# Clearing the cls-key tile on the engines instead of by a 4 MB transfer, in the attention stages of a small vision transformer

### What is the reference?

```python
def reference(...):
    h = _L0_tok_ref(x, L0_tok_learnable_weights)
    h = jnp.concatenate([jnp.broadcast_to(cls_tok, ...), h], axis=1)      # (16, 257, 256)
    h = h + _L0_attn_ref(_layernorm(h), Wq, Wk, Wv, Wo)                   # rope, 16 heads, 4 kv heads
    h = h + _L0_ffn_ref(_layernorm(h), ...)                               # 4 experts, top 2
    h = h + _L1_attn_ref(_layernorm(h), W_kqv, b_kqv, W_proj, b_proj, slopes)
    h = h + _L1_ffn_ref(_layernorm(h), w_gate, w_up, w_down)
    return h

# of _L1_attn_ref
    bias = slopes[:, None, None] * jnp.tril(rel)
    bias = jnp.where(j > i, NEG_INF, bias)
    attn = jax.nn.softmax(attn + bias[None], axis=-1)
```

### Which lines change?

`ZK` and the transfer from it are gone. GpSimd clears the second half of `KBA` (8 of 16 images) in its step n = -2, and VectorE the first half in its step n = -1, after the cls rounding. In `at1` the bias chain (six small operations that make `AH` and `AL`) moves from VectorE to GpSimd, where it stands behind the cls rounding and ahead of the next gathers; `AUG` is no longer a copy of the constant key rows but is cleared by GpSimd, and the constant rows are added when `KS` is written. The identity is loaded with the other first constants, under one semaphore.

```diff
-        ZK = s.sb("ZK", [P, NPAIR * P], F16)
...
-        firsts_ = [(RAW[:], w.rearrange("(k p) f -> p k f", p=P)), (ROWQ[:], stack_q), (ROWK[:], stack_k)]
+        firsts_ = [(ID[:], ident), (RAW[:], w.rearrange("(k p) f -> p k f", p=P)), (ROWQ[:], stack_q), (ROWK[:], stack_k)]
...
-            sp.dma_start(ID[:], ident).then_inc(id_in, 16)
...
-                sp.wait_ge(bias_step, 8)
+                sp.wait_ge(k_zero, 1)
+                sp.wait_ge(bias_step, 6)
...
-            sp.wait_ge(zk, 1)
-            sp.dma_start(KBA[:].rearrange("p b q c -> p b (q c)"), ZK[:].rearrange("p (b c) -> p b c", b=1).broadcast_to([P, B, NPAIR * P])).then_inc(kba_zero, 16)
...
                 cls_expert_rows()
                 expert_rows(0)
+                pool.memset(AUG[:], 0.0).then_inc(k_zero, 1)
...
-            pool.wait_ge(id_in, 16)
+            pool.wait_ge(f_in, NFIRST)
             pool.tensor_copy(IDH[:], ID[:]).then_inc(idh, 1)
             pool.wait_ge(xc1, 2)
             pool.tensor_tensor(XLC[:], XFC[:], XHC[:], ALU.subtract).then_inc(xc2, 1)
+            if causal:
+                steps = [0]
+
+                def link(ins):
+                    steps[0] += 1
+                    ins.then_inc(bias_step, 1)
+                    pool.wait_ge(bias_step, steps[0])
+                for par in range(2):
+                    link(pool.tensor_scalar(AF[:, par], POS[0:NPAIR], SLC[:, par:par + 1], None, ALU.mult))
+                    link(pool.tensor_copy(AH[:, par], AF[:, par]))
+                    link(pool.tensor_tensor(AL[:, par], AF[:, par], AH[:, par], ALU.subtract))
+
             def clear_keys():
 
                 if not causal:
                     pool.memset(QBA[:], 0.0).then_inc(k_zero, 1)
+                pool.memset(KBA[:, B // 2:], 0.0).then_inc(k_zero, 1)
...
-                link(nc.vector.memset(AUG[:, :, KEY:KEY + 1], 0.0))
-                link(nc.vector.tensor_copy(AUG[:, :, 0:KEY], ROWK[:].rearrange("p (a t) -> p a t", a=1).broadcast_to([P, NPAIR, KEY])))
-                for par in range(2):
-                    link(nc.vector.tensor_scalar(AF[:, par], POS[0:NPAIR], SLC[:, par:par + 1], None, ALU.mult))
-                    link(nc.vector.tensor_copy(AH[:, par], AF[:, par]))
-                    link(nc.vector.tensor_tensor(AL[:, par], AF[:, par], AH[:, par], ALU.subtract))
...
             def key_rows(k):
+                rows = ROWK[:].rearrange("p (a t) -> p a t", a=1).broadcast_to([P, KP, KEY])
                 if causal:
                     dve.wait_ge(aug_in, 64)
-                    nc.vector.tensor_copy(KS[:, k], AUG[:, :, 0:KEY]).then_inc(stacks, 1)
+                    nc.vector.tensor_tensor(KS[:, k], AUG[:, :, 0:KEY], rows, ALU.add).then_inc(stacks, 1)
...
                 nc.vector.tensor_tensor(CKL[:], CK_[:], CKH[:], ALU.subtract).then_inc(setup, 1)
+                nc.vector.memset(KBA[:, 0:B // 2], 0.0).then_inc(setup, 1)
                 nc.vector.memset(KBC[:], 0.0).then_inc(setup, 1)
...
-                if not causal:
-                    dve.wait_ge(k_zero, 1)
-                dve.wait_ge(kba_zero, 16)
-                dve.wait_ge(setup, SETUP_C + (4 if causal else 5))
+                dve.wait_ge(k_zero, 2)
+                dve.wait_ge(setup, SETUP_C + (5 if causal else 6))
...
                 if n == -3:
-                    nc.vector.memset(ZK[:], 0.0).then_inc(zk, 1)
                     if causal:
-                        bias_rows()
                         experts_in(-1)
```

More of the change, by code:

```diff
@@ L691, in attention @@
             scale = s.sem("inverse_deviations")
-        id_in = s.sem("identity_in")
         f_in = s.sem("first_consts_in")
         c_in = s.sem("const_in")
-        k_zero = s.sem("cls_queries_cleared")
-        zk = s.sem("zero_row_written")
-        kba_zero = s.sem("cls_keys_cleared")
+        k_zero = s.sem("cls_keys_cleared")
         one = s.sem("ones_written")
@@ L1581, in query_rows @@
                     nc.vector.memset(QS[:, k], 0.0).then_inc(stacks, 1)
[L1583 to L1591, removed]
-                link(nc.vector.memset(AUG[:, :, KEY:KEY + 1], 0.0))
-                link(nc.vector.tensor_copy(AUG[:, :, 0:KEY], ROWK[:].rearrange("p (a t) -> p a t", a=1).broadcast_to([P, NPAIR, KEY])))
-                for par in range(2):
-                    link(nc.vector.tensor_scalar(AF[:, par], POS[0:NPAIR], SLC[:, par:par + 1], None, ALU.mult))
-                    link(nc.vector.tensor_copy(AH[:, par], AF[:, par]))
-                    link(nc.vector.tensor_tensor(AL[:, par], AF[:, par], AH[:, par], ALU.subtract))
             def key_rows(k):
+                rows = ROWK[:].rearrange("p (a t) -> p a t", a=1).broadcast_to([P, KP, KEY])
                 if causal:
                     dve.wait_ge(aug_in, 64)
-                    nc.vector.tensor_copy(KS[:, k], AUG[:, :, 0:KEY]).then_inc(stacks, 1)
+                    nc.vector.tensor_tensor(KS[:, k], AUG[:, :, 0:KEY], rows, ALU.add).then_inc(stacks, 1)
                 else:
-                    nc.vector.tensor_copy(KS[:, k], ROWK[:].rearrange("p (a t) -> p a t", a=1).broadcast_to([P, KP, KEY])).then_inc(stacks, 1)
+                    nc.vector.tensor_copy(KS[:, k], rows).then_inc(stacks, 1)
             def cls_columns():
```

### Where does the old version spend its time?

The page is one execution under the profiler, slowest core; times in us unless marked ns, Lnnn a source line. Parts: engine busy times, 40 slices in busy tenths (PEclk is TensorE's granted clock), DMA queues, the critical chain, the costliest instruction groups (busy, mean ns, idle before and its releaser), DMA issues. The chain is left out here.

```text
span 2166.4 us, 49002 instructions
## 1 busy us (share of the span) xinstructions
PE 1731.6 (80%) x17458; PEld 1301.7 (60%) x17475; DVE 1227.9 (57%) x2481; ACT 1036.9 (48%) x1558; POOL 511.2 (24%) x516
## 2 busy tenths in 40 slices
PE   8999927999996710599999999994499999943663
PEld 6888824666654610488888888883355656521442
DVE  5888846777874252133333333334677877528774
ACT  6776624666663122133333333332266666434774
POOL 3333312222220048300000000002534343102552
PEclk9999957999999555699999999997599999966998
DMA  9400040111110135111001001003322222110002
GB/s 283 152 2 2 2 148 25 34 29 34 29 34 4 44 127 183 59 33 36 29 29 39 29 29 39 29 25 111 103 64 71 68 65 63 36 60 0 0 0 78
DMA packets 113207, 120.64 MB, mean 56 GB/s; under 512 B 15504, under 2 KB 101024, under 8 KB 112800
## 3 DMA queue, kind: packets, MB, share of 16 engines
q1 hardware_dynamic: 106784, 101.71, 14.9%
q0 software_dynamic: 6272, 16.85, 2.5%
HBM read 56.03 MB, written 31.53 MB: 40 GB/s over the span
## 5 line engine op out<-in xcount | busy, mean ns | idle before, releaser
L1715 DVE TENSOR_REDUCE at_MX<-at_BANKS 128x4 f32<-128x1024 f32 (+1 forms) x224 | 267.8, 1220 | 103.1 <-PE at_BANKS L1293 102.8
L1069 ACT ACTIVATE at_PT<-at_BANKS 128x1024 f32<-128x1024 f32 (+1 forms) x256 | 227.1, 916 | 162.5 <-PE at_BANKS L1326 159.8
L2292 DVE SCALAR_TENSOR_TENSOR moe_XN<-moe_P,moe_XN 128x512 f32<-128x512 f32 x144 | 99.6, 691 | 360.3 <-PE moe_P L2156 360.3
L2072 ACT ACTIVATE moe_XN<-moe_P 128x512 f32<-128x512 f32 x144 | 86.0, 597 | 324.9 <-PE moe_P L2156 324.9
L2169 PE MATMUL moe_PY<-moe_W2H,moe_XN 128*128 x1152 | 201.8, 274 | 2.3 <-DVE moe_XN L2296 2.3
L2156 PE MATMUL moe_P<-moe_XN,moe_W1H 128*128 128x256 f16 x1152 | 197.7, 274 | 3.2 <-DVE moe_XN L2285 1.5
L2156 PE MATMUL moe_P<-moe_XN,moe_W3H 128*128 128x256 f16 x1152 | 197.4, 273 | 0.0
L2169 PE MATMUL moe_PY<-moe_W2L,moe_XN 128*128 x576 | 157.7, 274 | 0.0
L2156 PE MATMUL moe_P<-moe_XN,moe_W1L 128*128 128x256 f16 x576 | 157.6, 274 | 0.0
L2156 PE MATMUL moe_P<-moe_XN,moe_W3L 128*128 128x256 f16 x576 | 157.4, 273 | 0.0
L870 POOL DMA_INDIRECT at_YG<-moe_ys,SLOTI x2 | 1.7, 852 | 605.2 <-POOLq L66 604.9
(11 more groups left out here) (391 smaller groups left out, 4224.2 us busy)
## 6 DMA issues: line engine op xcount, KB each, us to landing
tok_X<-in_x SPq DMA_DIRECT2D x48, 256.0 KB, 3.8
moe_RAW<-in_w SPq DMA_DIRECT2D x12, 1024.0 KB, 6.2
moe_xs<-tok_ZERO SPq DMA_DIRECT2D x36, 256.0 KB, 2.8
moe_XG<-moe_xs SPq DMA_DIRECT2D x36, 256.0 KB, 2.8
moe_ys<-moe_YB SPq DMA_DIRECT2D x36, 256.0 KB, 2.2
at_KBA<-at_ZK SPq DMA_DIRECT2D x2, 4096.0 KB, 17.7
at_QS<-at_RH SPq DMA_DIRECT2D x128, 32.0 KB
at_QS<-at_RH SPq DMA_DIRECT2D x64, 64.0 KB
```

The costliest lines, as they stand in the source:

```text
L1069: nc.scalar.activation(PT[:, p % 4, :, 0:w_], slots.at(f"T{p}")[:, :, 0:w_], ACT.Exp, scale=SCALE).then_inc(pt, 1)
L1715: nc.vector.tensor_reduce(out, src, AX.X, ALU.max).then_inc(mx, 1)
L2072: nc.scalar.activation(SG[:, fp % 2], P13[:, fp % 2], ACT.Silu, scale=1.0 / WS).then_inc(sg, 1)
L2292: nc.vector.scalar_tensor_tensor(out=GF[:, fp % 2], in0=P13[:, 2 + fp % 2], scalar=1.0 / WS, in1=SG[:, fp % 2], op0=ALU.mult, op1=ALU.mult ...
```

### What were the times without the change?

| | us |
|---|---|
| median of 3 runs | 2168.3 |
| the runs | 2157.11 to 2168.73 |
| the profiled execution's own time | 2168.3 |
| its span | 2166.4 |
| PE busy | 1731.6 (80%) |
| DVE busy | 1227.9 (57%) |
| ACT busy | 1036.9 (48%) |
| POOL busy | 511.2 (24%) |

### Faster or slower?

The kernel now needs 0.61% more time.

| | before | after |
|---|---|---|
| median | 2164.48 us | 2177.0 us |
| range | 2157.11 to 2168.73 | 2172.82 to 2184.31 |
| span of the profiled execution | 2166.4 | 2177.0 |
| VectorE busy | 1227.9 | 1244.9 |
| GpSimd busy | 511.2 | 531.5 |

The ratio is 1.0061 with a 95% interval of 1.0045 to 1.0077: slower by 0.6%, about 13 us. (The median of before is now that of 10 runs; it was 2168.3 us from 3.)

The account below looks back on a forecast made before the run. Set-up in both attention stages was taken as bounded by dependencies, not TensorE; -4 us in the first and net -3 in the second sum to -7, from 2168.3 to 2161.0 us, range 2154.0 to 2168.0.

Parts of the forecast that it names:

- the 4 MB transfer delays what is issued behind it: Both attention stages: the KBA clear takes 17.7 us to land; behind it, stage one's 4 KB of cls values takes 10.8 us.
- The query-stack copies of stage one, forecast 5 us earlier: Stage one: SyncE no longer waits for the 4 MB landing, so the copies start about 5 us earlier than 309.41.
- GpSimd's clear takes 6.8 to 7.6 us and fills idle time: Stage one: clearing 8,192 elements a partition, eight times a 0.95 us clear, nearly fills GpSimd's idle time before its 302.37 addition.
- Stage one, forecast 4 us shorter: First attention stage: TensorE starts the scores of the first image some 4 us earlier, counted as -4.
- that half: Stage one: VectorE's clear takes 3.6 us and moves the filling of KBA to about 319.5, ending last instead of the copies.
- Stage two, the gathered rows used about 5 us earlier: Second attention stage: the expert rows are used about 5 us earlier, near 1520, counted as -5 to -6.
- the slower key-row additions fall into idle time: Second attention stage: adding the key rows is slower but falls into idle time; no cost in us is given.
- VectorE's own clear costs 3 us in stage two: Stage two: VectorE is busy from the cls columns on, so its 3.6 us clear costs about 3, leaving net -3.
- The way to slower that was named: Both stages: GpSimd and VectorE hinder each other, GpSimd's clear takes twice 7 us, about 9 each; near 2179, slower chance 0.04.
- The hint that it named: A 2.84 us cast beside GpSimd's work, whose 2,048 elements would take 1.9 us at the rate of the clear above it.

### Why was the prediction wrong?

The forecast was 2161 us, within 0.5% of before; measured was 2177.0 us against 2164.48, slower by 0.6%.

**The main cause.** In the second attention stage VectorE is held by GpSimd's clear of its half of `KBA`. The bias rows, now made on GpSimd, reach VectorE late: it idles 9.53 us for them, then adds the constant rows in 5.09 us where a copy took 1.16. So it takes up the gathered rows no earlier than before, and its variance operation on two elements a partition, 0.15 us otherwise, meets GpSimd's clear of 6.94 us and lasts 7.44 us. ScalarE waits in order behind it, and the whole set-up with it. From its weights transfer to VectorE's first copy of cls scores the stage needs 74.7 us against 64.0 before, and these 10.7 us are about the 10.6 by which the traced span grew. With GpSimd's half of the clear given to VectorE in this stage alone, the stage needed 67.6 us and the kernel 2170.86 us. With only the bias chain back on VectorE the stage needed 62.9 us and the kernel 2165.86 us, a ratio of 1.0007 (0.9992 to 1.0023) to before. Either edit frees the variance operation; the second brings the gathered rows forward too. Most of what was left with the first, 3.1 of 3.6 us, is VectorE's own half of the clear.

**Step by step.** Stage one is counted from its weights transfer to TensorE's first cls scores, stage two to the copy named above.

- That the 4 MB transfer delays what is issued behind it: right. The 4 KB of cls values landed in 1.3 us instead of 10.8, and in stage two, with the bias chain back on VectorE, the gathered rows were in use 27.3 us after the stage's start instead of 32.4. The query-stack copies of stage one, forecast 5 us earlier, started 3.8 us earlier with the clear wholly on VectorE.
- That GpSimd's clear takes 6.8 to 7.6 us and fills idle time: its length was right (6.92 and 6.94 us), its price was not. This is the step that failed. It counted idle time of GpSimd alone and put the cost for VectorE at nothing, where the clear held one operation for 7.44 us in stage two. In stage one the cast that fills `at_KS` took 3.13 us instead of 0.63, and 6.03 us where the clear came 6.6 us earlier in the stage.
- Stage one, forecast 4 us shorter: it was 4.2 longer. One part was not priced at all although the diff shows it: the identity's cast now waits for all first constants, 8.91 us idle. Yet with that wait alone undone the stage still took 39.6 us (40.6 with it, 36.4 before), because the clear, now earlier, held the cast ahead of the low weights. With the clear wholly on VectorE, and the wait undone, it took 35.6. The 4 us came only when VectorE's own half was moved into idle time as well (32.2 us), so the forecast also took that half too lightly here.
- Stage two, the gathered rows used about 5 us earlier: they were used 0.6 us earlier. The chain on GpSimd takes from 1508.96 to 1513.34 in the trace and its rows reach VectorE only at 1517.89, behind four small transfers.
- That the slower key-row additions fall into idle time: they did not. The first took 5.09 us at the end of the idle time; the third took 3.23 us, and beside it GpSimd's subtraction took 3.19 instead of 1.60. The stage lost 1.3 us in that part.
- That VectorE's own clear costs 3 us in stage two: right in the set-up. It lasts 3.47 us, and with it moved ahead the stage was 3.1 us shorter; the total did not show that.
- The way to slower that was named, the two engines hindering each other, gave 2179, outside the stated range. Its cause is what happened, its prices are not: it had GpSimd's clear at twice 7 us and on the path, about 9 us in each stage. In fact GpSimd's clear kept its length and VectorE's small operations grew to it, with 4.2 us lost in stage one and 10.7 in stage two; that 2179 is so near to 2177 is in part chance. The hint that it named was stronger than it was read: the 2.84 us cast beside GpSimd's work was compared with an estimate of 1.9 us, and a cast of the same shape took 1.22 us in the same trace of before.

```profile
1510.87 1.22 DVE L1579 CAST at_QS<-at_ROWQ 128x2048 f16<-128x2048 f32 x1
```

Of theories on VectorE's load there is a plain test: the two kernels in which VectorE did the whole clear, 3.5 us more a stage than in the change, and the bias chain too, took 2160.61 and 2160.4 us, ratios of 0.9992 and 0.9985 to before.

**What stays open.** Why the first addition of the key rows took 5.09 us, the second 2.28 and the third 3.23: GpSimd's subtraction and addition of 128x512 ran beside the first, and a subtraction beside the third, but no run took them away. And how much of the 4.2 us of stage one reaches the total. From its weights transfer to its last `at_OCL`, stage one took 414.3 us against 411.5 before. But the untouched stretch from there to the start of stage two took 791.0 against 794.6, so that stage two starts 0.4 us earlier in the trace of the change; in the eight traces that stretch took 789.4 to 794.6 us. Single traces can't settle differences of 4 us in what follows a set-up.

### What carries over to other kernels?

An idle slot of GpSimd is free only if VectorE runs nothing in it that copies, casts or does `tensor_scalar` out of SBUF: look at what VectorE executes in the same microseconds, above all at small operations with a chain behind them. A long clear belongs on VectorE, in a wait of VectorE's own, when it may as well be done there: half the tile took 3.47 us on it, written as 4096 words of 32 bits, and 6.92 us on GpSimd, written as 8192 of 16. Where it has to stay on GpSimd, the width is worth a try. GpSimd cleared 128x1024 in 0.95 us as float16 and in 0.96 us as float32, so its half written as 4096 words should take about 3.5 us; that is an estimate from these rows, and no run tried it:

```profile
1500.17 0.96 POOL L877 MEMSET at_V<- 128x1024 f32 x1
```

And when a semaphore is merged into a group's or a chain is moved to another engine, write down the new arrival time of each consumer before summing up the gains.

### What did the runs show of the hardware?

While GpSimd cleared `KBA` (128x8192 float16, 6.92 to 6.95 us in all traces), operations of VectorE on data in SBUF were either not touched or held to its end. Held: the cast of 128x1024 f32 to f16 (0.63 us alone; 3.13, 4.30 and 6.03 us by how early in the clear it came) and the `tensor_scalar` on 128x2 f32 (0.15 us alone, 7.44 beside the clear). The row of the latter starts 0.43 us before the clear's, in the last of GpSimd's gather issues; with the clear away it took 0.42 us and ended just behind that issue, so it probably waited for the issue first, which no run shows by itself. Not held: a clear of 128x1024 uint32 (0.91 us in both cases), a `tensor_scalar` that reads 128x256 from PSUM (0.88 us for two, beside the clear and elsewhere), and a `scalar_tensor_tensor` on 128x896 (1.08 us before, and this one, in the trace of the change, wholly inside the clear):

```profile
302.75 1.09 DVE L1791 SCALAR_TENSOR_TENSOR at_WL<-at_RAW,at_WH 128x896 f16<-128x896 f32 x1 [4.96 <-ACT at_WH L1007]
```

The Trainium skill, "SBUF — State Buffer", section "Who interferes with whom", says that `copy`, `cast` and `tensor_scalar` can enter a mode that takes the port pair shared with GpSimd, and that the second to come then waits for the whole instruction of the first. The traces agree, with the 6.03 us and the 7.44 us above. The same section says that an instruction of VectorE with two SBUF inputs contends only with GpSimd instructions that read SBUF; the unchanged 1.09 us beside a clear, which reads nothing, agrees.
